# A convolution stage of a one-core Trainium2 kernel takes its images one after the other, in whole-row loads

## The chip, the cores and the metric

The kernel runs on one NeuronCore of a Trainium2 chip. Its engines run side by side and wait for one another through semaphores: TensorE (PE) multiplies matrices into PSUM, ScalarE (ACT) applies functions, VectorE (DVE) copies and takes statistics, GpSimd (POOL) does elementwise work, SyncE (SP) issues the DMA transfers between device memory and the on-chip SBUF, which 16 DMA engines carry. The metric is the device time of one execution in microseconds (us); what is compared is the median of several.

## The reference, cut to what matters

The input is 32 images of 96 channels, 56 x 56. Layer 0 is three convolutions, each with a batch norm whose mean and variance are taken over all images, so that each is complete only when its whole convolution is done:

```python
out = jax.nn.relu(batchnorm(conv(x, ternarize(w1)), g1, b1))
out = jax.nn.relu(batchnorm(conv(out, ternarize(w2), stride=1, pad=1, groups=planes), g2, b2))
out = batchnorm(conv(out, ternarize(w3)), g3, b3)
return out + x
```

`w1` takes 96 channels to 576, `w2` is a 3 x 3 filter for each of the 576, and `w3` takes 576 back to 96 at each pixel. Layer 1 (an attention with Fourier transforms and a feed-forward part in 8 bits) follows and is not touched. What matters here is the line with `w3`: at each of the 3136 pixels of an image a 96 x 576 matrix is multiplied with relu of the scaled second convolution, and mean and variance of the outcome are taken over everything.

## The kernel before

The program has stages, one after the other with a barrier between them: setup, statistics of the first convolution, first and second convolution (their outcome, `z2`, goes to device memory as `z2_scratch`, 576 x 3136 fp32 an image), the project stage, and the tokens stage with all of layer 1. The change is in the project stage alone, which turns `z2_scratch` into `z3_scratch` (96 x 3136 an image) and takes the third batch norm's statistics. The profile calls both scratch tensors `z_scratch`.

The project stage works on 16 pairs of images. The 576 channels are four blocks of 128 partitions and one of 64. The blocks of 128 of both images lie in `z2m` (128 partitions, image, block, pixel); the two blocks of 64 share `z2t`, the first image's on partitions 0 to 63, the second's on 64 to 127. Together they fill nine rows of 3136 fp32 in each partition; there is room for one pair, and each part is loaded again as soon as it has been used.

- SP (`project_dma`, `load_quarter`) loads by quarters of the pixels, 784 columns: for each image a DMA of 4 x 128 rows (L833) and one of 64 rows (L835). A quarter of the next pair is issued when `p_full` (the semaphore `conv3_done`) says that the last matmuls on that quarter are done. After the second and the fourth quarter it stores half of both images (L846). All of it goes through SP's queue in program order.
- ScalarE (`project_scalar`) applies the second batch norm and relu in place: for each quarter four activations of 128 x 784 an image (L865), and one for the shared 64-row blocks of both images (L868).
- TensorE (`project_tensor`) works in 8 chunks of 392 columns. In a chunk it does for each image four matmuls over 128 rows (L888), and then for each image the matmul over its 64 rows (L893), on the lower or the upper half of the array's rows. There are 8 PSUM banks; chunk `c` of image `m` uses bank `(2c+m) % 8`, and waits by `s_stat` (`z3_stats`) until VectorE has read what stood there. In the profile one fp32 matmul is two records.
- VectorE (`project_vector`) copies each bank to `z3` in SBUF (L912) and takes its statistics (L914). When all pairs are done, it aggregates the statistics (L929) and the tokens stage can begin.

Of the kernel before, what the change touches and what calls it, by code (L numbers as in the profile page):

```python
# [18 lines left out]
ACT = mybir.ActivationFunctionType  # L19
# [5 lines left out]
C = 96  # L25
PL = 576
GRP = 5
W = 56
TOK = W * W
# [14 lines left out]
QS = 7  # L44
QN = QS * W
NQ = TOK // QN
# [54 lines left out]
def build(nc, x4, cw1, g1, b1, cw2, g2, b2, cw3, g3, b3, aw1, bn1g, bn1b, bn1m, bn1v, ar, ai, arb, aib,  # L101
          aw2, bn2g, bn2b, bn2m, bn2v, fw1, fb1, fw2, fb2, t1_d, t4_d, g2_d, g3_d, ident_d, lane_d, out4):
    NB = x4.shape[0]
    NP = NB // 2
    COUNT = float(NB * TOK)
    x = x4.rearrange("b c h w -> b c (h w)")
    out = out4.rearrange("b c h w -> b c (h w)")
    z2_d = nc.dram_tensor("z2_scratch", (NB, UN, 2, 32, 4, 2 * QN), F32, kind="Internal").ap()
    z3_d = nc.dram_tensor("z3_scratch", (NB, C, TOK), F32, kind="Internal").ap()
# [5 lines left out]
    with keep:  # L115
        def sb(name, shape, dt=F32, ctx=keep):
            return ctx.enter_context(nc.sbuf_tensor(name, shape, dt))

        def sem(name, ctx=keep):
            return ctx.enter_context(nc.semaphore(name))  # L120
# [19 lines left out]
        w3T = sb("w3T", [128, GRP, C], ctx=early)  # L140
# [8 lines left out]
        s2 = sb("s2", [128, 2, GRP], ctx=early)  # L149
# [13 lines left out]
        st = ExitStack()  # L163
# [204 lines left out]
        st = ExitStack()  # L368
# [136 lines left out]
        st = ExitStack()  # L505
        with st:
# [28 lines left out]
            s_stat = sem("z2_stats", st)  # L535
# [270 lines left out]

        st = ExitStack()
        with st:
            QC = TOK // 4
            z2m = sb("z2m", [128, 2, 4, TOK], ctx=st)  # L810
            z2t = sb("z2t", [128, TOK], ctx=st)
            z3 = sb("z3", [C, 2, 2, 2, QC], ctx=st)
            stats = sb("stats3", [C, NP, 2, NQ * 6], ctx=st)
            mv = sb("mv3", [C, 2], ctx=st)
            gtmp = [sb(f"ptmp{k}", [C, 1], ctx=st) for k in range(2)]
            pps = [st.enter_context(nc.psum_tensor(f"pps{k}", [C, 512], F32)) for k in range(NQ)]
            ldm = [[sem(f"z2_loaded{q}_{m}", st) for m in range(2)] for q in range(4)]
            ldt = [sem(f"z2_last_loaded{q}", st) for q in range(4)]
            h2_ready = sem("h2_ready", st)
            p_full = sem("conv3_done", st)  # L820
            z3_ready = sem("z3_copied", st)
            s_stat = sem("z3_stats", st)
            stz = [sem(f"z3_stored{h}", st) for h in range(2)]
            s_ch = sem("project_chain", st)
            s_var = sem("bn3_var", st)
            s_std = sem("bn3_std", st)
            block = st.enter_context(nc.Block())

            def load_quarter(sp, i, q):
                cols = slice(q * QC, q * QC + QC)  # L830
                for m in range(2):
                    src = z2_d[2 * i + m].rearrange("u g c y x -> (u g c) (y x)")[:, cols]
                    sp.dma_start(z2m[:, m, :, cols], src[0:512, :].rearrange("(t p) x -> p t x", p=128)  # L833
                                 ).then_inc(ldm[q][m], 16)
                    sp.dma_start(z2t[64 * m:64 * m + 64, cols], src[512:576, :]).then_inc(ldt[q], 16)  # L835

            def project_dma(sp, i, more):
                for q in range(4):
                    if more:
                        sp.wait_ge(p_full, (i * 4 + q + 1) * 4)  # L840
                        load_quarter(sp, i + 1, q)
                    if q % 2 == 1:
                        sp.wait_ge(z3_ready, (i * 2 + q // 2 + 1) * 8)
                        for m in range(2):
                            to = z3_d[2 * i + m].rearrange("c (a h x) -> h c a x", a=2, h=2)[q // 2]
                            sp.dma_start(to, z3[:, q // 2, m, :, :]).then_inc(stz[q // 2], 16)  # L846

            @block.sync
            def _(sp):
                for q in range(4):  # L850
                    load_quarter(sp, 0, q)
                with sp.Fori(0, NP - 1) as i:
                    project_dma(sp, i, True)
                project_dma(sp, NP - 1, False)
                for h in range(2):
                    sp.wait_ge(stz[h], 32 * NP)

            def project_scalar(act, i):
                for q in range(4):
                    cols = slice(q * QC, q * QC + QC)  # L860
                    for m in range(2):
                        act.wait_ge(ldm[q][m], i * 16 + 16)
                        for t in range(4):
                            v = z2m[:, m, t, cols]
                            nc.scalar.activation(v, v, ACT.Relu, bias=s2[:, 1, t:t + 1], scale=s2[:, 0, t:t + 1]  # L865
                                                 ).then_inc(h2_ready, 1)
                    act.wait_ge(ldt[q], i * 32 + 32)
                    nc.scalar.activation(z2t[:, cols], z2t[:, cols], ACT.Relu, bias=s2[:, 1, 4:5], scale=s2[:, 0, 4:5]  # L868
                                         ).then_inc(h2_ready, 1)

            @block.scalar
            def _(act):
                with act.Fori(0, NP) as i:
                    project_scalar(act, i)
                act.wait_ge(s_var, 1)
                nc.scalar.activation(gtmp[0][:, :], gtmp[0][:, :], ACT.Sqrt).then_inc(s_std, 1)

            def project_tensor(pe, i):
                for c in range(NQ):
                    cols = slice(c * QN, c * QN + QN)  # L880
                    banks = [pps[(2 * c + m) % 8][:, 0:QN] for m in range(2)]
                    ready = (i * 4 + c // 2) * 9
                    for m in range(2):
                        if c % 2 == 0:
                            pe.wait_ge(h2_ready, ready + 4 * m + 4)
                        wait_count(pe, s_stat, (i * NQ + c) * 2 + m - 7)
                        for t in range(4):
                            nc.tensor.matmul(banks[m], w3T[:, t, :], z2m[:, m, t, cols], start=(t == 0), stop=False)  # L888
                    if c % 2 == 0:
                        pe.wait_ge(h2_ready, ready + 9)  # L890
                    for m in range(2):
                        half = slice(64 * m, 64 * m + 64)
                        nc.tensor.matmul(banks[m], w3T[half, 4, :], z2t[half, cols], start=False, stop=True  # L893
                                         ).then_inc(p_full, 1)

            @block.tensor
            def _(pe):
                project_tensor(pe, 0)
                with pe.Fori(1, NP) as i:
                    project_tensor(pe, i)  # L900

            def project_vector(dve, i):
                for c in range(NQ):
                    h, o = c // 4, c // 2 % 2
                    for m in range(2):
                        n = (i * NQ + c) * 2 + m + 1
                        bank = pps[(2 * c + m) % 8]
                        dve.wait_ge(p_full, n)
                        if c % 4 == 0 and m == 0:
                            wait_count(dve, stz[h], i * 32)  # L910
                        to = z3[:, h, m, c % 2, :].rearrange("p (a b) -> p a b", b=W)[:, o:o + 2 * QS - 1:2, :]
                        nc.vector.tensor_copy(to, bank[:, 0:QN].rearrange("p (a b) -> p a b", b=W)  # L912
                                              ).then_inc(z3_ready, 1)
                        nc.vector.bn_stats(stats[:, i, m, c * 6:c * 6 + 6], bank[:, 0:QN]).then_inc(s_stat, 1)  # L914
# [799 lines left out]
```

## Time and profile before

| | us |
|---|---|
| median of 3 runs (lowest to highest) | 5963.15 (5949.41 to 5972.06) |
| the profiled execution | 5949.41 |
| its span in the profile | 5947.6 |
| TensorE busy | 5426.3 (91%) |
| VectorE busy | 3628.5 (61%) |
| ScalarE busy | 3418.6 (57%) |
| GpSimd busy | 1708.1 (29%) |

The profiled execution is one of the three runs timed. The span goes from its first to its last instruction. In the slices of the page each digit is a fortieth of the span, 148.7 us, with the busy share in tenths (9 is 90% or more); PEclk is the clock that TensorE was granted, in tenths of 2.4 GHz. The project stage is about slices 15 to 20. The DMA rows count the core's 16 DMA engines. A group of instructions is named by its line in the kernel, its engine, and the tile it writes and reads; "busy" of matmuls is wider than their pace, since they overlap in the pipeline.

### The profile page before, as it was taken

How to read it: one execution, taken by the hardware profiler on the slowest of the kernel's cores; microseconds unless marked ns; L12 is line 12 of the kernel's file. 1: busy time of each engine (PE TensorE's matmuls, PEld its weight loads, DVE VectorE, ACT ScalarE, POOL GpSimd, SP SyncE). 2: the span in 40 equal slices, each digit the busy share in tenths (PEclk: the TensorE clock that was granted, in tenths of full speed). 3: DMA queues.
4: the chain of work that ended last, by engine and by line, in shares of the span. 5: the costliest groups of instructions: out<-in, count | busy, mean ns of one | idle time of the engine just before them, and what ended most of it. 6: DMA issues, size and time to landing. Idle time of an engine off the chain costs nothing.

```text
span 5947.6 us, 161991 instructions
## 1 busy us (share of the span) xinstructions
PE 5426.3 (91%) x59604; PEld 3538.5 (59%) x59604; DVE 3628.5 (61%) x6670; ACT 3418.6 (57%) x5674; POOL 1708.1 (29%) x964
## 2 busy tenths in 40 slices
PE   4979999999999969999868999999999999999996
PEld 4956565555555534444356666666667666666663
DVE  1046666666666643333327787777777778777775
ACT  2445555555555546666446666666666666666652
POOL 0047676667666600000011111111111111111100
PEclk9989999999999989999969999999989999889986
DMA  3646666666666579999846655655655665565551
GB/s 82 155 119 163 164 158 159 163 151 162 162 161 164 138 250 334 341 334 332 266 128 164 170 156 156 170 160 157 167 161 160 165 169 154 157 168 152 157 134 43
DMA packets 553255, 1042.04 MB, mean 175 GB/s; under 512 B 178512, under 2 KB 347280, under 8 KB 535888
## 3 DMA queue, kind: packets, MB, share of 16 engines
q1 hardware_dynamic: 552512, 1031.93, 62.6%
q8 instruction: 491, 8.04, 0.6%
q14 instruction: 252, 2.06, 0.1%
HBM read 552.39 MB, written 478.94 MB: 173 GB/s over the span
## 4 chain that ended last, share of the span: by engine, by line
PE 34%; issue 7%; DMA 3%; ACT 2%; DVE 2%; POOL 1%; SPq 1%; ACTq 0%; POOLq 0%; DVEq 0%
PE bank_w L1327 6%; PE bank_s L1336 4%; PE bank_x L1282 4%; PE bank_o L1307 3%; PE bank_l L1237 3%; PE bank_c L1290 3%; PE bank_c L1291 2%; PE bank_o L1318 2%; PE bank_c L1297 2%; POOL onat L1527 1%; PE bank_l L1264 1%; PE bank_x L1279 1%; DMA d<-c_scratch 1%; PE bank_l L1225 1%; ACT h L1400 1%
## 5 line engine op out<-in xcount | busy, mean ns | idle before, releaser
L718 POOL TENSOR_TENSOR hlo<-h,hhi 128x1682 f16<-128x1682 f32 x288 | 977.0, 3392 | 522.6 <-DVE hhi L749 522.6
L733 DVE BATCH_NORM_STATS2 stats<-z 128x392 f32 (+1 forms) x1152 | 597.0, 560 | 592.4 <-ACT z L670 553.6
L1519 POOL TENSOR_TENSOR y<-zin,x_tok 96x448 f32<-96x448 f32 x224 | 263.2, 1175 | 2207.2 <-ACT zin L1475 2160.2
L680 ACT ACTIVATE h<-c1ps,s 128x1512 f32<-128x1512 f32 x288 | 465.0, 1615 | 748.2 <-PE c1ps L596 748.2
L888 PE MATMUL pps<-z2m,w3T 128*96 128x392 f32 x2048 | 707.6, 499 | 13.9 <-ACT z2m L865 13.9
L617 PE MATMUL dwps<-hhi,taps 64*64 64x392 f16 x13824 | 699.1, 334 | 0.3 <-issue 0.3
L617 PE MATMUL dwps<-hlo,taps 64*64 64x392 f16 x13824 | 690.8, 330 | 2.6 <-issue 2.6
L865 ACT ACTIVATE z2m<-z2m,s 128x784 f32<-128x784 f32 x512 | 491.0, 1029 | 253.1 <-DMA z2m<-z_scratch 253.0
L1527 POOL TENSOR_TENSOR onat<-tb,o 96x448 f32<-96x448 f32 x224 | 242.7, 1084 | 1143.4 <-DVE o L1586 1143.4
L888 PEld LDWEIGHTS pps<-z2m,w3T 128*96 128x96 f32 x2048 | 324.8, 164 | 387.2 <-issue 367.6
L617 PEld LDWEIGHTS dwps<-hlo,taps 64*64 64x64 f16 x13824 | 408.4, 107 | 188.9 <-issue 8.7
L617 PEld LDWEIGHTS dwps<-hhi,taps 64*64 64x64 f16 x13824 | 385.1, 107 | 177.7 <-issue 4.7
L912 DVE COPY z<-pps 96x392 f32<-96x392 f32 x256 | 141.5, 553 | 564.3 <-PE pps L893 441.1
L596 PE MATMUL c1ps<-xhi,t1h 96*32 96x504 f16 (+1 forms) x4608 | 412.6, 348 | 72.5 <-issue 46.4
L1469 ACT ACTIVATE h<-bank_w,rt 112x192 f32<-112x192 f32 x896 | 325.9, 417 | 252.7 <-PE bank_s L1336 127.3
L1400 ACT ACTIVATE h<-bank_l 128x448 f16<-128x448 f32 x672 | 344.1, 544 | 198.9 <-PE bank_l L1264 196.4
L1327 PE MATMUL bank_w<-w1a,y 97*112 97x193 f32 x1792 | 425.0, 364 | 29.2 <-ACT h L1469 15.9
L1336 PE MATMUL bank_s<-h,t1c 112*128 112x192 f32 x1792 | 389.2, 341 | 5.2 <-ACT a L1462 5.2
L1327 PEld LDWEIGHTS bank_w<-w1a,y 97*112 97x112 f32 x1792 | 309.8, 195 | 114.5 <-ACT h L1469 75.5
L596 PE MATMUL c1ps<-xlo,t1h 96*32 96x504 f16 (+1 forms) x4608 | 374.2, 346 | 0.0
L1290 PE MATMUL bank_c<-w2p,zp 128*112 128x96 f32 x1856 | 350.7, 271 | 12.7 <-DVE cc L1648 12.7
L1548 DVE SCALAR_TENSOR_TENSOR s_plus<-bank_x,diag,d_minus 128x448 f32<-128x448 f32 (+2 forms) x384 | 245.2, 639 | 163.0 <-ACT d_minus L1385 162.5
(218 smaller groups left out, 10110.4 us busy)
## 6 DMA issues: line engine op xcount, KB each, us to landing
z_scratch<-z SPq DMA_DIRECT2D x1152, 196.0 KB, 3.2
z2m<-z_scratch SPq DMA_DIRECT2D x128, 1568.0 KB, 19.6
a_scratch<-a SPq DMA_DIRECT2D x224, 384.0 KB, 2.8
bt<-a_scratch SPq DMA_DIRECT2D x96, 672.0 KB, 8.1
c_scratch<-cc SPq DMA_DIRECT2D x128, 336.0 KB, 4.2
d<-c_scratch SPq DMA_DIRECT2D x128, 336.0 KB, 4.4
xa<-in_x_dram SPq DMA_DIRECT2D x32, 1176.0 KB, 7.3
xin<-in_x_dram SPq DMA_DIRECT2D x32, 1176.0 KB, 8.3
```

What stands on the lines that cost most here:

```text
L596: ins = nc.tensor.matmul(c1[32 * q:32 * q + 32, k, 0:cols], t1h[:, 64 * u + 32 * g:64 * u + 32 * g + 32], part[:, m, rows, :], start=(part ...
L617: ins = nc.tensor.matmul(dw[64 * j:64 * j + 64, r, g, 0:QN], taps[half, u, da, dx, :, :].rearrange("p y c -> p (y c)"), part[half, s, a0:a ...
L680: nc.scalar.activation(to, src, ACT.Relu, bias=s1[:, 1, u:u + 1], scale=s1[:, 0, u:u + 1]).then_inc(h_ready, 1)
L718: nc.gpsimd.tensor_tensor(to, h, hi, ALU.subtract).then_inc(lo_ready, 1)
L733: nc.vector.bn_stats(stats[:, i, v, at:at + 6], z2[:, v % 3, g, r, :]).then_inc(s_stat, 1)
L865: nc.scalar.activation(v, v, ACT.Relu, bias=s2[:, 1, t:t + 1], scale=s2[:, 0, t:t + 1]).then_inc(h2_ready, 1)
L888: nc.tensor.matmul(banks[m], w3T[:, t, :], z2m[:, m, t, cols], start=(t == 0), stop=False)
L1290: nc.tensor.matmul(o, zp[:, k1 // 8 % 2, k1 % 8, :], w2p[:, :], start=True, stop=False)
L1327: ins = nc.tensor.matmul(WB[0:TP, 0, e * (H + 1):(e + 1) * (H + 1)], y[:, par, 2 * g + e, :, :].rearrange("p a b -> p (a b)"), w1a[:, :], ...
L1336: ins = nc.tensor.matmul(SB[:, 0, e * H:e * H + H], t1c[:, 2 * g + e, :], h[:, g % 2, e * H:e * H + H], start=True, stop=True)
L1400: nc.scalar.activation(h16[:, c % 2, q, :], LL[k % 2][:, 0, 0:CH], ACT.Copy).then_inc(h16_done, 1)
L1469: nc.scalar.activation(h[:, g % 2, e * H:e * H + H], WB[0:TP, 0, e * (H + 1):e * (H + 1) + H], ACT.Relu, scale=rt[:, g % 2, e, :]).then_in ...
```

## The change

The loop over both images inside a chunk becomes a loop over images outside. In the new kernel:

- `z2m` and `z2t` become one tile `z2in` of nine slots of 3136 columns; `slot_of` puts block `t < 4` of image `m` in slot `5m + t`, and the 64-row blocks of both images in slot 4, on the partitions as before.
- `load_parts` loads one image of the next pair block by block, each DMA a whole block (128 x 3136, or 64 x 3136), when all 8 chunks of that image of the current pair are done. Each block has a semaphore of its own.
- ScalarE activates a whole block at a time, five an image (the 64-row block of each image by itself).
- TensorE waits for the five activations of an image and then does its 8 chunks: four matmuls over 128 rows, one over 64 rows, in bank `c`.
- An image is stored whole, by one DMA. `z3_scratch` has the same layout as before.

```diff
-            z2m = sb("z2m", [128, 2, 4, TOK], ctx=st)
-            z2t = sb("z2t", [128, TOK], ctx=st)
-            z3 = sb("z3", [C, 2, 2, 2, QC], ctx=st)
+            z2in = sb("z2in", [128, 9, TOK], ctx=st)
+            z3 = sb("z3", [C, 2, TOK], ctx=st)
...
+            def slot_of(m, t):
+
+                return (5 * m + t, 0, 128) if t < 4 else (4, 64 * m, 64 * m + 64)
+
+            def load_parts(sp, i, m):
+                for t in range(GRP):
+                    k, a, b = slot_of(m, t)
+                    src = z2_d[2 * i + m].rearrange("u g c y x -> (u g c) (y x)")[128 * t:128 * t + b - a, :]
+                    sp.dma_start(z2in[a:b, k, :], src).then_inc(ldz[GRP * m + t], 16)
+
+            def project_dma(sp, i, more):
                 for m in range(2):
...
+                    if more:
+                        sp.wait_ge(p_full, (i * 2 + m + 1) * NQ)
+                        load_parts(sp, i + 1, m)
+                    sp.wait_ge(z3_ready, (i * 2 + m + 1) * NQ)
+                    sp.dma_start(z3_d[2 * i + m], z3[:, m, :]).then_inc(stz[m], 16)
...
+                for m in range(2):
+                    for t in range(GRP):
+                        k, a, b = slot_of(m, t)
+                        act.wait_ge(ldz[GRP * m + t], i * 16 + 16)
+                        nc.scalar.activation(z2in[a:b, k, :], z2in[a:b, k, :], ACT.Relu, bias=s2[a:b, 1, t:t + 1],
+                                             scale=s2[a:b, 0, t:t + 1]).then_inc(h2_ready, 1)
...
             def project_tensor(pe, i):
-                for c in range(NQ):
-                    cols = slice(c * QN, c * QN + QN)
-                    banks = [pps[(2 * c + m) % 8][:, 0:QN] for m in range(2)]
-                    ready = (i * 4 + c // 2) * 9
-                    for m in range(2):
-                        if c % 2 == 0:
-                            pe.wait_ge(h2_ready, ready + 4 * m + 4)
-                        wait_count(pe, s_stat, (i * NQ + c) * 2 + m - 7)
+                for m in range(2):
+                    pe.wait_ge(h2_ready, i * (2 * GRP) + GRP * (m + 1))
+                    for c in range(NQ):
+                        wait_count(pe, s_stat, (i * 2 + m - 1) * NQ + c + 1)
+                        cols = slice(c * QN, c * QN + QN)
                         for t in range(4):
-                            nc.tensor.matmul(banks[m], w3T[:, t, :], z2m[:, m, t, cols], start=(t == 0), stop=False)
-                    if c % 2 == 0:
-                        pe.wait_ge(h2_ready, ready + 9)
-                    for m in range(2):
+                            nc.tensor.matmul(pps[c][:, 0:QN], w3T[:, t, :], z2in[:, 5 * m + t, cols],
+                                             start=(t == 0), stop=False)
                         half = slice(64 * m, 64 * m + 64)
-                        nc.tensor.matmul(banks[m], w3T[half, 4, :], z2t[half, cols], start=False, stop=True
-                                         ).then_inc(p_full, 1)
+                        nc.tensor.matmul(pps[c][:, 0:QN], w3T[half, 4, :], z2in[half, 4, cols],
+                                         start=False, stop=True).then_inc(p_full, 1)
```

VectorE's order follows: its loop over images goes outside too, with bank `c`, and a chunk fills the same rows of the image as before. Two places show how instructions move.

TensorE, the first two chunks of the stage before, each of both images: `pps0` to `pps3` are PSUM banks, `h2_ready` counts activations.

```order
L888 MATMUL pps0<-z2m,w3T 96x392 [waits h2_ready]
L888 MATMUL pps0<-z2m,w3T 96x392 x3
L888 MATMUL pps1<-z2m,w3T 96x392 [waits h2_ready]
L888 MATMUL pps1<-z2m,w3T 96x392 x3
L893 MATMUL pps0<-z2t,w3T 96x392 [waits h2_ready]
L893 MATMUL pps1<-z2t,w3T 96x392
L888 MATMUL pps2<-z2m,w3T 96x392 x4
L888 MATMUL pps3<-z2m,w3T 96x392 x4
L893 MATMUL pps2<-z2t,w3T 96x392
L893 MATMUL pps3<-z2t,w3T 96x392
```

And TensorE's first three chunks now, all of one image:

```order
L876 MATMUL pps0<-z2in,w3T 96x392 [waits h2_ready]
L876 MATMUL pps0<-z2in,w3T 96x392 x3
L879 MATMUL pps0<-z2in,w3T 96x392
L876 MATMUL pps1<-z2in,w3T 96x392 x4
L879 MATMUL pps1<-z2in,w3T 96x392
L876 MATMUL pps2<-z2in,w3T 96x392 x4
L879 MATMUL pps2<-z2in,w3T 96x392
```

Two 64-row matmuls (L893) stood side by side behind eight of 128 rows; now one (L879) stands behind four. The wait for activations is once an image.

SP's queue in the loop over pairs before, the first quarter of a turn (`conv3_done` counts finished chunks):

```order
L833 ISA [waits conv3_done]
L833 DMA z2m<-z2_scratch 128x4x784
L835 ISA
L835 DMA z2t<-z2_scratch 64x784
L833 ISA
L833 DMA z2m<-z2_scratch 128x4x784
L835 ISA
L835 DMA z2t<-z2_scratch 64x784
```

And SP's queue now, a whole half of a turn (`z3_copied` counts copied banks):

```order
L834 ISA [waits conv3_done]
L834 DMA z2in<-z2_scratch 128x3136
L834 ISA
L834 DMA z2in<-z2_scratch 128x3136
L834 ISA
L834 DMA z2in<-z2_scratch 128x3136
L834 ISA
L834 DMA z2in<-z2_scratch 128x3136
L834 ISA
L834 DMA z2in<-z2_scratch 64x3136
L842 ISA [waits z3_copied]
L842 DMA z3_scratch<-z3 96x3136
```

Four waits for TensorE a pair, each followed by the loads of a quarter of both images, become two, each followed by the loads of one image.

## Rows read from the trace of the kernel before

**Rows 1.** the page, 40 slices of the span: busy tenths, GB/s.

```profile
PE   4979999999999969999868999999999999999996
...
DMA  3646666666666579999846655655655665565551
GB/s 82 155 119 163 164 158 159 163 151 162 162 161 164 138 250 334 341 334 332 266 128 164 170 156 156 170 160 157 167 161 160 165 169 154 157 168 152 157 134 43
```

**Rows 2.** stretches: us, busy (records) by engine, clock, DMA share, GB/s.

```profile
core 0: us, PE busy (x) PEld busy (x) DVE busy (x) ACT busy (x) POOL busy (x), PEclk, DMA share, GB/s
2140.70:2946.00 805.30, 805.29 (x2560) 356.51 (x2560) 252.22 (x508) 546.77 (x572) 0.00 (x0) 1.00 1.01 329
```

**Rows 3.** order of time, TensorE: start, busy us, line, tile, records.

```profile
2312.65 5.51 PE L888 MATMUL pps<-z2m,w3T 128*96 128x392 f32 x16
2318.09 0.90 PE L893 MATMUL pps<-z2t,w3T 64*96 64x392 f32 x4
2318.92 5.51 PE L888 MATMUL pps<-z2m,w3T 128*96 128x392 f32 x16
...
2325.19 5.51 PE L888 MATMUL pps<-z2m,w3T 128*96 128x392 f32 x16
```

**Rows 4.** waits from 2140 to 2946: total, times, longest.

```profile
PE pps L888 <- ACT z2m L865: 13.9, 1, 13.9
ACT z2m L865 <- DMA z2m<-z_scratch: 244.7, 124, 4.5
DVE z L912 <- PE pps L893: 436.8, 105, 20.2
```

**Rows 5.** order of time, TensorE's weight loads of that chunk.

```profile
2312.65 0.24 PEld L888 LDWEIGHTS pps<-z2m,w3T 128*96 128x96 f32 x2 [0.58 <-issue]
2313.06 0.16 PEld L888 LDWEIGHTS pps<-z2m,w3T 128*96 128x96 f32 x1 [0.17 <-issue]
2313.39 0.16 PEld L888 LDWEIGHTS pps<-z2m,w3T 128*96 128x96 f32 x1 [0.17 <-issue]
```

**Rows 6.** the 64-row tile, until 2312.15, then 2312.2 to 2312.3.

```profile
L893 PE MATMUL pps<-z2t,w3T x2: 567/567/567, 2311.8 to 2311.8; 64*96 64x392 f32 x2
L893 PE MATMUL pps<-z2t,w3T x4: 489/528/567, 2311.8 to 2312.2; 64*96 64x392 f32 x4
```

**Rows 7.** order of time, VectorE: in the stage, then its end.

```profile
2312.75 0.56 DVE L912 COPY z<-pps 96x392 f32<-96x392 f32 x1 [4.29 <-PE pps L893]
...
2946.02 0.56 DVE L912 COPY z<-pps 96x392 f32<-96x392 f32 x1 [4.28 <-PE pps L893]
...
2948.04 7.08 DVE L929 BATCH_NORM_AGGREGATE mv<-stats 96x2 f32<-96x1536 f32 x1
```

**Rows 8.** stretches of 1 us in the first loads.

```profile
2139.00:2140.00 1.00, 0.00 (x0) 0.00 (x0) 0.00 (x0) 1.00 (x2) 0.00 (x0) 0.50 1.04 411
2141.00:2142.00 1.00, 1.00 (x2) 0.37 (x2) 0.00 (x0) 0.00 (x0) 0.00 (x0) 0.50 1.04 210
...
2151.00:2152.00 1.00, 1.00 (x4) 0.49 (x3) 0.72 (x2) 0.01 (x1) 0.00 (x0) 1.00 1.04 213
```

**Rows 9.** order of time, all engines, start of the stage.

```profile
2130.01 0.42 SPq L833 DMA_DIRECT2D z2m<-z_scratch  x1
...
2136.81 1.04 ACT L865 ACTIVATE z2m<-z2m,s 128x784 f32<-128x784 f32 x1 [8.38 <-DMA z2m<-z_scratch]
...
2140.70 8.17 PE L888 MATMUL pps<-z2m,w3T 128*96 128x392 f32 x16 [13.87 <-ACT z2m L865]
```

**Rows 10.** groups of ScalarE: records, busy us, mean ns.

```profile
L865 ACT ACTIVATE z2m<-z2m,s 128x784 f32<-128x784 f32 x512 | 491.0, 1029 | 253.1 <-DMA z2m<-z_scratch 253.0
L680 ACT ACTIVATE h<-c1ps,s 128x1512 f32<-128x1512 f32 x288 | 465.0, 1615 | 748.2 <-PE c1ps L596 748.2
```

**Rows 11.** DMA issues of the whole run: KB each, median us to landing.

```profile
xa<-in_x_dram SPq DMA_DIRECT2D x32, 1176.0 KB, 7.3
...
t1c<-table_t SPq DMA_DIRECT2D x1, 1568.0 KB, 8.8
```

More of the change, by code:

```diff
@@ L808, in build @@
         with st:
-            QC = TOK // 4
-            z2m = sb("z2m", [128, 2, 4, TOK], ctx=st)
-            z2t = sb("z2t", [128, TOK], ctx=st)
-            z3 = sb("z3", [C, 2, 2, 2, QC], ctx=st)
+            z2in = sb("z2in", [128, 9, TOK], ctx=st)
+            z3 = sb("z3", [C, 2, TOK], ctx=st)
             stats = sb("stats3", [C, NP, 2, NQ * 6], ctx=st)
@@ L816, in build @@
             pps = [st.enter_context(nc.psum_tensor(f"pps{k}", [C, 512], F32)) for k in range(NQ)]
-            ldm = [[sem(f"z2_loaded{q}_{m}", st) for m in range(2)] for q in range(4)]
-            ldt = [sem(f"z2_last_loaded{q}", st) for q in range(4)]
+            ldz = [sem(f"z2_loaded{k}", st) for k in range(2 * GRP)]
             h2_ready = sem("h2_ready", st)
@@ L822, in build @@
             s_stat = sem("z3_stats", st)
-            stz = [sem(f"z3_stored{h}", st) for h in range(2)]
+            stz = [sem(f"z3_stored{m}", st) for m in range(2)]
             s_ch = sem("project_chain", st)
@@ L827, in build @@
             block = st.enter_context(nc.Block())
-            def load_quarter(sp, i, q):
-                cols = slice(q * QC, q * QC + QC)
-                for m in range(2):
[L832 to L838, printed above, removed]
-                    if more:
[L840 to L843, printed above, removed]
-                        for m in range(2):
-                            to = z3_d[2 * i + m].rearrange("c (a h x) -> h c a x", a=2, h=2)[q // 2]
-                            sp.dma_start(to, z3[:, q // 2, m, :, :]).then_inc(stz[q // 2], 16)
+            def slot_of(m, t):
[6 more added lines that the diff above has]
+            def project_dma(sp, i, more):
+                for m in range(2):
+                    if more:
+                        sp.wait_ge(p_full, (i * 2 + m + 1) * NQ)
+                        load_parts(sp, i + 1, m)
+                    sp.wait_ge(z3_ready, (i * 2 + m + 1) * NQ)
+                    sp.dma_start(z3_d[2 * i + m], z3[:, m, :]).then_inc(stz[m], 16)
             @block.sync
             def _(sp):
-                for q in range(4):
-                    load_quarter(sp, 0, q)
+                for m in range(2):
+                    load_parts(sp, 0, m)
                 with sp.Fori(0, NP - 1) as i:
@@ L854, in _ @@
                 project_dma(sp, NP - 1, False)
-                for h in range(2):
-                    sp.wait_ge(stz[h], 32 * NP)
+                for m in range(2):
+                    sp.wait_ge(stz[m], 16 * NP)
             def project_scalar(act, i):
-                for q in range(4):
-                    cols = slice(q * QC, q * QC + QC)
-                    for m in range(2):
[L862 to L869, printed above, removed]
+                for m in range(2):
+                    for t in range(GRP):
[3 more added lines that the diff above has]
+                                             scale=s2[a:b, 0, t:t + 1]).then_inc(h2_ready, 1)
             @block.scalar
@@ L878, in project_tensor @@
             def project_tensor(pe, i):
-                for c in range(NQ):
-                    cols = slice(c * QN, c * QN + QN)
-                    banks = [pps[(2 * c + m) % 8][:, 0:QN] for m in range(2)]
-                    ready = (i * 4 + c // 2) * 9
-                    for m in range(2):
-                        if c % 2 == 0:
-                            pe.wait_ge(h2_ready, ready + 4 * m + 4)
-                        wait_count(pe, s_stat, (i * NQ + c) * 2 + m - 7)
+                for m in range(2):
+                    pe.wait_ge(h2_ready, i * (2 * GRP) + GRP * (m + 1))
+                    for c in range(NQ):
+                        wait_count(pe, s_stat, (i * 2 + m - 1) * NQ + c + 1)
+                        cols = slice(c * QN, c * QN + QN)
                         for t in range(4):
-                            nc.tensor.matmul(banks[m], w3T[:, t, :], z2m[:, m, t, cols], start=(t == 0), stop=False)
-                    if c % 2 == 0:
-                        pe.wait_ge(h2_ready, ready + 9)
-                    for m in range(2):
+                            nc.tensor.matmul(pps[c][:, 0:QN], w3T[:, t, :], z2in[:, 5 * m + t, cols],
+                                             start=(t == 0), stop=False)
                         half = slice(64 * m, 64 * m + 64)
-                        nc.tensor.matmul(banks[m], w3T[half, 4, :], z2t[half, cols], start=False, stop=True
-                                         ).then_inc(p_full, 1)
+                        nc.tensor.matmul(pps[c][:, 0:QN], w3T[half, 4, :], z2in[half, 4, cols],
+                                         start=False, stop=True).then_inc(p_full, 1)
             @block.tensor
@@ L902, in project_vector @@
             def project_vector(dve, i):
[L903 to L907, printed above, removed]
+                for m in range(2):
+                    wait_count(dve, stz[m], i * 16)
+                    for c in range(NQ):
+                        n = (i * 2 + m) * NQ + c + 1
                         dve.wait_ge(p_full, n)
[L909 to L912, printed above, removed]
+                        r0 = 2 * QS * (2 * (c % 2) + c // 4) + c // 2 % 2
+                        to = z3[:, m, :].rearrange("p (a b) -> p a b", b=W)[:, r0:r0 + 2 * QS - 1:2, :]
+                        nc.vector.tensor_copy(to, pps[c][:, 0:QN].rearrange("p (a b) -> p a b", b=W)
                                               ).then_inc(z3_ready, 1)
-                        nc.vector.bn_stats(stats[:, i, m, c * 6:c * 6 + 6], bank[:, 0:QN]).then_inc(s_stat, 1)
+                        nc.vector.bn_stats(stats[:, i, m, c * 6:c * 6 + 6], pps[c][:, 0:QN]).then_inc(s_stat, 1)
             @block.vector
```

## Prediction

> **What bounds the kernel now.** I read the busy slices first [rows 1]. The change touches the slices of the third batch norm's convolution alone (here the project stage), where TensorE shows 9 tenths and the DMA engines 9 tenths with 334 GB/s. Two things look full, so the question is which one sets the pace. The stretches [rows 2] say when the stage runs: loads from 2130.0, matmuls from 2140.70 to 2946.0 us, and in these 805.3 us TensorE is busy for 805.29 us with 2,560 records at a granted clock of 1.00. A busy TensorE can still be a slow one, so I looked at its regularity [rows 3]: 16 records of 128 rows begin at 2312.65, 4 records of 64 rows at 2318.09, the next 16 at 2318.92, and again 16 at 2325.19. Each chunk of both images takes 6.27 us, to the hundredth. An engine fed late would not be that even. The waits [rows 4] agree: for TensorE there is one in the whole stage, the 13.9 us before its first matmul. ScalarE waits 244.7 us for loads and VectorE 436.8 us for TensorE. So TensorE bounds the stage: 8 chunks x 6.27 = 50.2 us a pair of images, 16 pairs = 803 us, and 2.7 us more because the first 16 records took 8.17 us, the first of them at a granted clock of 0.50, 1.2 GHz, after the idle time before the stage, where later ones take 5.51 [rows 3, 8, 9]. The DMA engines carry 16.86 MB a pair (14.45 loaded, 2.41 stored), which over 50.2 us is 336 GB/s. They just keep up.
>
> **What a chunk is made of.** The 128-row records come every 0.33 us, weight load to weight load, except after a switch of row height: then 0.41 passes (2312.65 to 2313.06) [rows 5]. The pace is the 392 columns twice at 2.4 GHz, 0.327, and I read 0.329. With 16 starts, 0.41 + 14 x 0.329 puts the last at 2317.67, so 0.42 passes to the first 64-row record. The four 64-row records take 0.83 to the next 128-row one [rows 3]. They are not four in a row: two run from 2311.8 and are alone until 2312.2, then the other two join or follow [rows 6]. An fp32 matmul is two records. VectorE's copy of the first image's bank starts only at the end of the second wave (2312.75) [rows 7], so a wave holds one record of each image, one on array rows 0 to 63 and the other on 64 to 127. The two images' last group costs what one would.
>
> **The change part by part.** *TensorE's order.* Before, a chunk is both images: 8 matmuls of 128 rows, then the two of 64 rows side by side. Now a chunk is one image: 4 and 1. Counts of matmuls and columns stay, but (a) the 64-row matmul has no partner, and (b) the row height switches 32 times a pair instead of 16. One chunk of one image: 8 records of 128 rows are 0.41 + 6 x 0.329 + 0.42 = 2.80 us, then two 64-row records one after the other, 0.41 + 0.42 = 0.83 us, together 3.63 us where half of 6.27 = 3.14 stood. With 256 such chunks: 929.3 us, and 2.7 for the low clock at the start, 932.0 against 805.3, **+126.7 us**. No trace row has a lone 64-row pair, so bounds: if neither switch nor exposed weight load cost anything, 10 x 0.329 = 3.29 us; if each switch also waited for the matmul before it to end (0.49 us, the record's own length [rows 6]), 2.38 + 0.49 + 0.41 + 0.49 = 3.77 us. I take 3.63, which copies the intervals seen.
>
> A sentence on the rule behind it: the Trainium skill, TensorEngine Tiling (Array Packing), Key Properties, says that changing the tiling mode, and not just the tile, drains the engine. The trace shows 0.42 us where 0.33 stands between equal records [rows 3, 5], so a switch has a price here, but smaller than a full drain to the record's end would have; by the rule taken at its word the chunk is the 3.77 above.
>
> *Loads.* Before, a load is a quarter of the columns of an image (four blocks of 128 rows in one DMA) and a small one of 64 rows; now it is a whole block of 128 x 3136, five a turn. Bytes are the same. What is new: an image's buffer is free only when all its 8 chunks are done, and its first chunk waits for all 5 loads and 5 activations. The work of one buffer in a row is thus loads, last activation, 8 chunks. Loads: from the first issue (2130.01) to the first activation (2136.81) 6.8 us for 1.6 MB [rows 9]; every further 1.6 MB at the 411 GB/s of [rows 8] is 3.9 to 4.0 us; the 64-row load has 0.8 MB, and the slices between the 128-row loads, in which those of 64 rows pass, show 210 to 213 GB/s [rows 8], so 3.8 us. Together 6.8 + 3 x 4.0 + 3.8 = 22.6 us. The activation of 128 x 784 takes 1.03 us, the one of 1512 columns 1.62 [rows 10], that is 0.80 ns a column more, so 3136 columns take 1.03 + 2352 x 0.80 ns = 2.9 us (4.1 as four of 784; less than 2.9 would change nothing). The buffer is ready 22.6 + 2.9 + 0.1 = 25.6 us after it is freed. Meanwhile TensorE works on the other image for 8 x 3.63 = 29.0 us. So the load is hidden with 3.4 us to spare, **0 us**; if that cover is gone, each us of delay beyond it costs 16 us in the sum. SP issues the store of a finished image behind its 5 loads and nobody waits for it within the turn: VectorE needs it a pair later, TensorE's banks are freed by statistics 29 us old.
>
> The 64-row load is the one place where row height costs the DMA engines. The Trainium skill, SBUF — State Buffer, on the DMA port swizzle, has 64 adjacent partitions reach only 8 of the 16 ports, some 218 GB/s; the trace agrees with 210. Were it not so, the buffer would be ready 1.8 us sooner and the sum unchanged.
>
> DMA time a pair: 2 x (3 x 4.0 + 4.0 + 3.8) for loads and 2 x 4.0 for stores (taken from the whole-image load of 96 rows, 7.3 us to landing less the same 2.8 us of start [rows 11]), 47.6 us of 58.1. ScalarE: 10 x 2.9 = 29 us. VectorE: as before, about 16 us for 32 instructions. None decides.
>
> *Start and end.* Before, TensorE starts when an eighth of the first pair is there, 10.7 us after the first issue. Now it needs the whole first image: 25.6 us, **+14.9 us**. At the end two banks were copied and measured after the last matmul, 2.0 us [rows 7]; now one, **-1.0 us**. The last store of 1.2 MB runs beside the 7.1 us aggregation as before.
>
> **Sum.** 126.7 + 14.9 - 1.0 = +140.6 us on the profiled execution's 5949.4 us, 6090. That execution is the fastest of the three; the median is 13.7 above it. I forecast the median: 5963.2 + 140.6 = **6104 us**.
>
> **Rivals.**
> 1. *The switches are free* and a lone 64-row matmul goes at the normal pace: 3.29 to 3.46 us a chunk. 52.6 us a pair at the low end, still above the buffer's 25.6 + 26.3 = 51.9. Sum 842.2 + 2.7 - 805.3 + 13.9 = +54, 6017 us, up to 6061 at 3.46. For it: the pipeline runs even within one height. Against: both transitions show 0.41 and 0.42 in every chunk.
> 2. *The loads become the bound.* Rows of 12.5 KB might pass slower than those of 3 KB. The nearest row is the table load of 112 x 14 KB, 8.8 us to landing [rows 11], (8.8 - 2.8) for 1.61 MB, 268 GB/s. At that rate 16.86 MB need 62.9 us a pair, 4.8 above 58.1: +77, and the first image lands 7 us later: 6188 us. Against: the image loads of 96 rows of 12.5 KB land in 7.3 us, near the 6.8 in which 128 rows of 3 KB pieces are there [rows 9, 11], so long rows as such cost little.
> 3. *Not slower:* the lone 64-row matmul hides under its neighbours, since half the array's rows are idle and the next chunk goes to another bank. Then a chunk is 8 x 0.329 = 2.63 us, TensorE needs 42 us a pair, and the DMA engines set 47.6: 16 x (47.6 - 50.2) + 13.9 = -28 us, 5935. It decides below 3.08 us a chunk. Against: the next matmul wants all 128 rows, also those in use; the rows show no 128-row record begun while a 64-row one streams.
>
> **How the numbers follow.** The forecast 0.70 (its own range 6061 to 6140, from 3.46 to 3.77 us a chunk), switches free 0.13, loads 0.12, hidden 0.03, and 0.02 for what I don't see. The range 6040 to 6145 takes in half of the first rival and leaves out the second. About 0.5% (30 us) is what a measurement of this kernel can tell from no change. Only the third rival and the unseen reach it: faster 0.02, same 0.03, slower 0.95.
>
> **What would show it.** In the profile after: TensorE busy without waits in the stage, 3.63 us from one chunk's first 128-row record to the next; the stage's matmuls over 932 us; the 64-row records one after the other, never two at once; the DMA share at about 0.8 with idle gaps of a few us before each image's loads; ScalarE's last activation of an image some 3 us ahead of the first chunk that needs it; the first matmul 25.6 us after the first load. The forecast is wrong if TensorE waits for ScalarE at each image (rival 2), if chunks take under 3.46 us, or if the clock falls inside the stage.

## The result, and the profile after

The changed kernel takes 6112.6 us in the median (6098.3 to 6120.1, four runs) against 5962.7 for the kernel before (5949.4 to 5972.1). The ratio of the runs is 1.025, 95% interval 1.022 to 1.028: slower by 150 us, where 141 were forecast and 6104 us for the whole.

The page of the profile after: its span, and TensorE and the DMA engines in 40 slices:

```profile
span 6099.5 us, 160963 instructions
PE   4989999999999689999958999999999999999986
...
DMA  3646666666666577777735565556555655655551
GB/s 87 154 118 164 163 153 168 157 159 165 159 162 151 130 279 290 278 296 297 290 119 147 154 173 157 154 163 168 160 153 163 170 158 151 168 162 158 157 136 42
```

Against [rows 1] TensorE still shows 9 tenths in slices 16 to 20, but the DMA engines fell from 9 tenths to 7, and from 332 to 341 GB/s to 278 to 297. The same bytes pass in more time. The stage from its first matmul to its last, then a steady stretch (us, busy and records by engine, clock, DMA share, GB/s):

```profile
2151.60:3083.90 932.30, 932.24 (x2560) 375.56 (x2560) 265.68 (x510) 464.90 (x155) 0.00 (x0) 1.00 0.75 278
2300.00:2700.00 400.00, 400.00 (x1103) 161.32 (x1102) 115.30 (x222) 207.43 (x70) 0.00 (x0) 1.00 0.79 294
```

This answers [rows 2]: again 2,560 records, again no gap, again a clock of 1.00, and 932.3 us instead of 805.3. A row that says "100% busy" twice hides 127 us. The length of the stage shows it, and in a stretch of fixed length the count of records: 1,103 in 400 us, where the kernel before has 1,277:

```profile
2300.00:2700.00 400.00, 400.00 (x1277) 177.57 (x1276) 127.10 (x256) 274.06 (x287) 0.00 (x0) 1.00 1.03 336
```

TensorE and its order of time after (start, busy us, records):

```profile
2502.19 0.90 PE L879 MATMUL pps<-z2in,w3T 64*96 64x392 f32 x2
2503.02 2.87 PE L876 MATMUL pps<-z2in,w3T 128*96 128x392 f32 x8
2505.82 0.90 PE L879 MATMUL pps<-z2in,w3T 64*96 64x392 f32 x2
2506.65 2.87 PE L876 MATMUL pps<-z2in,w3T 128*96 128x392 f32 x8
2509.45 0.90 PE L879 MATMUL pps<-z2in,w3T 64*96 64x392 f32 x2
```

From 2503.02 to 2506.65 is 3.63 us for one chunk of one image; half of a chunk was 3.14 [rows 3]. Two 64-row records take 0.83 us, exactly what four took. The tile's answer for the stretches until 2502.3 and until 2502.65 shows why:

```profile
L879 PE MATMUL pps<-z2in,w3T x1: 567/567/567, 2502.2 to 2502.2; 64*96 64x392 f32 x1
...
L879 PE MATMUL pps<-z2in,w3T x2: 489/528/567, 2502.2 to 2502.6; 64*96 64x392 f32 x2
```

One record runs alone in each of the two waves in which two ran before [rows 6]. The loads after: SP's issue of an image's loads, ScalarE's last activations of that image, SP's next issue (order of time):

```profile
2503.27 2.83 SPq L834 DMA_DIRECT2D z2in<-z_scratch  x5
...
2522.25 3.00 ACT L859 ACTIVATE z2in<-z2in,s 128x3136 f32<-128x3136 f32 x1 [2.06 <-DMA z2in<-z_scratch]
...
2525.73 2.99 ACT L859 ACTIVATE z2in<-z2in,s 64x3136 f32<-64x3136 f32 x1 [0.47 <-DMA z2in<-z_scratch]
...
2532.34 2.89 SPq L834 DMA_DIRECT2D z2in<-z_scratch  x5
```

The image freed at about 2503.1 is ready at 2528.7, and TensorE takes it up when the other image is done, at 2532.06. That is 3.3 us to spare in this image; read in the same way for 25 images of the stage, the spare time lies between 2.6 and 4.2 us. TensorE's waits in the stage are one:

```profile
PE pps L876 <- ACT z2in L859: 29.9, 1, 29.9
```

It is the wait before the first matmul: TensorE idles for 29.9 us where it idled for 13.9 [rows 4], and the stage starts 26.7 us after its first load instead of 10.7 [rows 9].

**Where the 150 us are.** I take as the stage the time from its first load's issue to the issue of `t1c`, the first load of the tokens stage. It was 2130.0 to 2960.4, 830.4 us, and is 2124.9 to 3097.4, 972.5 us: +142.1. The rest of the 151.9 us between the two profiled executions is 5.1 us less ahead of the stage and 14.9 more behind it, in code that is the same. In the ten traces of this study the part behind the stage took between 2967.7 and 3012.3 us, and its length goes with TensorE's mean granted clock in it: 2967.7 to 2988.2 us in the four traces with 0.89, the kernel before among them, and 2992.7 to 3012.3 in the six with 0.88, among them the changed kernel. So I read the 14.9 us as scatter of the executions. But the four traces of the changed kernel and its variants are all among those six, so it is not shown that none of it is the change's. I compare kernels below by the stage in the trace, one trace each, which takes out that scatter, and give the ratio of the whole beside it.

| kernel | stage, us | against before | ratio of the whole (95%) |
|---|---|---|---|
| before | 830.4 | | 1 |
| changed | 972.5 | +142.1 | 1.025 (1.022 to 1.028) |
| before_unpaired | 962.6 | +132.2 | 1.021 (1.016 to 1.026) |
| before_same_half | 913.3 | +82.9 | 1.011 (1.006 to 1.016) |
| before_group2 | 827.2 | -3.2 | 1.001 (0.999 to 1.004) |
| after_group2 | 927.8 | +97.4 | 1.016 (1.011 to 1.021) |
| after_late1 | 989.8 | +159.4 | one run |
| after_late2 | 1145.4 | +315.0 | one run |
| before_group2_tail | 809.3 | -21.1 | 0.997 (0.995 to 0.999) |
| before_group4_tail | 800.5 | -29.9 | 0.995 (0.993 to 0.997) |

### The profile page after: what moved, and what is told of

It reads as the page before. It is cut to its first block and busy times, and to the rows that moved or that the text cites. A ratio compares the mean times of both kernels' runs of the same rounds, so it can differ in the third digit from the quotient of the medians.

```text
span 6099.5 us, 160963 instructions
## 1 busy us (share of the span) xinstructions
PE 5570.4 (91%) x59604; PEld 3566.1 (58%) x59604; DVE 3643.2 (60%) x6670; ACT 3347.3 (55%) x5258; POOL 1705.3 (28%) x964
## 5 line engine op out<-in xcount | busy, mean ns | idle before, releaser
L876 PE MATMUL pps<-z2in,w3T 128*96 128x392 f32 x2048 | 738.4, 503 | 29.9 <-ACT z2in L859 29.9
L859 ACT ACTIVATE z2in<-z2in,s 128x3136 f32<-128x3136 f32 (+1 forms) x160 | 479.9, 3000 | 448.4 <-DMA z2in<-z_scratch 448.3
L876 PEld LDWEIGHTS pps<-z2in,w3T 128*96 128x96 f32 x2048 | 313.8, 163 | 435.6 <-issue 405.6
L596 PE MATMUL c1ps<-xhi,t1h 96*32 96x504 f16 (+1 forms) x4608 | 411.6, 347 | 70.8 <-issue 44.7
```

The costliest lines, as they stand in the source:

```text
L596: ins = nc.tensor.matmul(c1[32 * q:32 * q + 32, k, 0:cols], t1h[:, 64 * u + 32 * g:64 * u + 32 * g + 32], part[:, m, rows, :], start=(part ...
L859: nc.scalar.activation(z2in[a:b, k, :], z2in[a:b, k, :], ACT.Relu, bias=s2[a:b, 1, t:t + 1], scale=s2[a:b, 0, t:t + 1]).then_inc(h2_ready, 1)
L876: nc.tensor.matmul(pps[c][:, 0:QN], w3T[:, t, :], z2in[:, 5 * m + t, cols], start=(t == 0), stop=False)
```

## The experiments

My theory: TensorE's order alone makes the loss, in two parts, the missing partner of each 64-row matmul and the doubled switches of row height, and the coarse loads cost only the start. The main rival: the loads and the coarse hand-over of buffers.

### TensorE's new order with the old loads (before_unpaired)

```diff
+                    if c % 2 == 0:
+                        pe.wait_ge(h2_ready, ready + 9)
                     for m in range(2):
-                        if c % 2 == 0:
-                            pe.wait_ge(h2_ready, ready + 4 * m + 4)
...
-                    if c % 2 == 0:
-                        pe.wait_ge(h2_ready, ready + 9)
-                    for m in range(2):
                         half = slice(64 * m, 64 * m + 64)
                         nc.tensor.matmul(banks[m], w3T[half, 4, :], z2t[half, cols], start=False, stop=True
```

> The kernel before, with its loads, stores and activations unchanged; in each chunk TensorE does the first image's four 128-row matmuls and its 64-row one, then the second image's. Theory (the whole loss but the start is TensorE's order: a lone 64-row matmul, and twice the switches of row height): 7.26 us a chunk of both images instead of 6.27, 58.1 us a pair, +127 us, and some 6 us more at the start since the first chunk now waits for both images' activations; about 6095 us. Rival (the whole-row loads and the coarse buffers cost it, the order of matmuls is nearly free): 5963 to 5975 us.

Measured: stage 962.6 us, +132.2; ratio 1.021. The order of time of TensorE, and the same 400 us stretch as above:

```profile
2302.64 2.87 PE L888 MATMUL pps<-z2m,w3T 128*96 128x392 f32 x8
2305.44 0.90 PE L890 MATMUL pps<-z2t,w3T 64*96 64x392 f32 x2
2306.27 2.88 PE L888 MATMUL pps<-z2m,w3T 128*96 128x392 f32 x8
...
2300.00:2700.00 400.00, 400.00 (x1103) 161.28 (x1102) 114.78 (x221) 236.06 (x247) 0.00 (x0) 1.00 0.85 292
```

3.63 us a chunk and 1,103 records in 400 us, both as in the changed kernel. The loss is there with the old loads, so the rival falls: of the +132.2 us, 6.5 are a longer wait before the first matmul (20.4 us against 13.9), and the rest lies in TensorE's matmuls in their new order. The two kernels also answer what whole-row loads do to the DMA engines at equal pace: their share is 0.85 with quarters and 0.79 with whole rows. They save some 3.5 us of DMA time a pair, in a stage that does not wait for it.

### The partner alone (before_same_half)

```diff
-                        half = slice(64 * m, 64 * m + 64)
+                        half = slice(0, 64)
```

> The kernel before, but the second image's 64-row matmul reads the first image's 64 rows, on the same half of the array (its output leaves out the second image's last 64 channels). Switches of row height stay as before, only the side-by-side run of the two goes. Theory: four 64-row records one after the other, 0.41 + 2 x 0.33 + 0.42 = 1.49 us instead of 0.83, 6.93 us a chunk, 128 x 0.66 = +84 us, about 6047 us. Rival (the pair did not run side by side, and only the number of switches counts): no change, 5963 us.

Measured: stage 913.3 us, +82.9 (84 expected); ratio 1.011. The 64-row weight loads and the next 128-row ones, in order of time:

```profile
2308.12 0.24 PEld L893 LDWEIGHTS pps<-z2t,w3T 64*96 64x96 f32 x2 [0.59 <-issue]
2308.53 0.16 PEld L893 LDWEIGHTS pps<-z2t,w3T 64*96 64x96 f32 x1 [0.17 <-issue]
2308.86 0.16 PEld L893 LDWEIGHTS pps<-z2t,w3T 64*96 64x96 f32 x1 [0.17 <-issue]
2309.60 0.24 PEld L888 LDWEIGHTS pps<-z2m,w3T 128*96 128x96 f32 x2 [0.58 <-issue]
```

With both images' rows on one half of the array the four records stand in a row, 1.48 us instead of 0.83. The switches are as many as before. So 83 us of the loss are the partner's. If nothing else is in TensorE's 127, the rest, some 44, is the switches', which the next run measures by itself.

### Fewer switches without a partner (after_group2)

```diff
-                    for c in range(NQ):
+                    for g in range(NQ // 2):
+                        cs = range(g * 2, g * 2 + 2)
+                        for c in cs:
...
+                        for c in cs:
+                            nc.tensor.matmul(pps[c][:, 0:QN], w3T[half, 4, :], z2in[half, 4, c * QN:c * QN + QN],
+                                             start=False, stop=True).then_inc(p_full, 1)
```

> The changed kernel, but the 64-row matmuls of two chunks of an image stand together behind their eight 128-row ones: half the switches, no partner. Theory: 5.44 + 1.49 = 6.93 us for two chunks instead of 7.26, 128 x 0.33 = -42 us against the changed kernel, about 6070 us. Rival (switches are free and the whole loss is the missing partner): 6112 us.

Measured: stage 927.8 us, 44.7 under the changed kernel's (42 expected); the whole 6051.3 us, ratio 1.016 to the kernel before. TensorE:

```profile
2303.24 5.51 PE L878 MATMUL pps<-z2in,w3T 128*96 128x392 f32 x16
2308.68 1.55 PE L881 MATMUL pps<-z2in,w3T 64*96 64x392 f32 x4
2310.17 5.51 PE L878 MATMUL pps<-z2in,w3T 128*96 128x392 f32 x16
```

6.93 us for two chunks where two took 7.26. The switches have a price apart from the partner, 0.33 us for a way there and back: 8 of these a pair went, 128 in all, and 128 x 0.33 = 42. The two parts, each measured by itself, add up: 82.9 + 44.7 = 127.6 us, where TensorE's matmuls took 127.0 us longer (932.3 against 805.3). With 16.0 us more at the start and 0.9 less at the end this is the stage's +142.1.

### The same idea in the kernel before (before_group2)

```diff
-                for c in range(NQ):
+                for g in range(NQ // 2):
+                    cs = range(g * 2, g * 2 + 2)
+                    for c in cs:
...
+                    pe.wait_ge(h2_ready, (i * 4 + cs[-1] // 2) * 9 + 9)
+                    for c in cs:
+                        cols = slice(c * QN, c * QN + QN)
+                        for m in range(2):
+                            half = slice(64 * m, 64 * m + 64)
+                            nc.tensor.matmul(pps[(2 * c + m) % 8][:, 0:QN], w3T[half, 4, :], z2t[half, cols],
+                                             start=False, stop=True).then_inc(p_full, 1)
```

> The kernel before, but the 128-row matmuls of two chunks (both images, four banks) are done first and then their four 64-row ones: half as many switches, still side by side. Theory (a switch costs about 0.17 us in and out together): a quarter takes 10.70 + 1.49 = 12.19 us instead of 12.54, 48.8 us a pair, 64 x 0.35 = -22 us, about 5940 us. Rival (the DMA engines are at their limit in the kernel before, 1.03 share): no gain, 5960 us or more.

Measured: stage 827.2 us, only 3.2 under before, and a ratio of 1.001 (0.999 to 1.004): no gain that can be told. The theory missed here and the rival held. TensorE:

```profile
2502.29 10.77 PE L889 MATMUL pps<-z2m,w3T 128*96 128x392 f32 x32
2512.99 1.56 PE L896 MATMUL pps<-z2t,w3T 64*96 64x392 f32 x8
2514.48 2.87 PE L889 MATMUL pps<-z2m,w3T 128*96 128x392 f32 x8
2517.94 8.14 PE L889 MATMUL pps<-z2m,w3T 128*96 128x392 f32 x24 [0.59 <-ACT z2m L865]
...
2300.00:2700.00 400.00, 392.52 (x1278) 181.57 (x1279) 124.13 (x256) 275.01 (x289) 0.00 (x0) 1.00 1.03 338
```

Where it does not wait, a quarter takes 12.19 us, as worked out. But now TensorE waits in between: after the start 14 times for activations, which wait for loads, 9.9 us in all, and four times for VectorE's statistics, 2.1 us. The DMA share is 1.03 and 338 GB/s, hardly more than the 336 of the kernel before. From its first matmul (2137.2) to its last (2935.7) are 798.5 us, 49.9 a pair where TensorE alone would take 48.8. I read 49.9 as about what the DMA engines need with the loads of before; the next two runs test it. The kernel before ran at 50.2, so it was bound by TensorE with some 0.3 us a pair to spare.

### One load for the two 64-row blocks (before_group2_tail, before_group4_tail)

Each 64-row load touches one half of the partitions. If both images' last 64 channels lie side by side in device memory, one DMA of 128 rows loads them. The first kernel has the grouping of before_group2 besides; the second groups four chunks.

```diff
+    z2t_d = nc.dram_tensor("z2t_scratch", (NP, 2, 2, 32, 4, 2 * QN), F32, kind="Internal").ap()
...
-                    dst = z2_d[2 * i + v // UN, v % UN, :, :, q, :].rearrange("g c x -> c g x")
+                    to = z2_d[2 * i + v // UN, v % UN] if v % UN < UN - 1 else z2t_d[i, v // UN]
+                    dst = to[:, :, q, :].rearrange("g c x -> c g x")
...
-                    sp.dma_start(z2t[64 * m:64 * m + 64, cols], src[512:576, :]).then_inc(ldt[q], 16)
+                sp.dma_start(z2t[:, cols], z2t_d[i].rearrange("m g c y x -> (m g c) (y x)")[:, cols]
+                             ).then_inc(ldt[q], 16)
...
-                    act.wait_ge(ldt[q], i * 32 + 32)
+                    act.wait_ge(ldt[q], i * 16 + 16)
```

> The kernel before with its 64-row matmuls grouped over two chunks as in before_group2, and the last 64 channels of a pair kept together in device memory, so that one DMA of 128 rows loads what two of 64 rows did. Theory (before_group2 won only 3 us since the DMA engines took 49.9 us a pair, part of it because 64-row loads pass at 210 GB/s): the loads need about 4 us a pair less, TensorE's 12.19 us a quarter decides, the stage goes from 830.4 to about 808 us, the whole to about 0.37% under the kernel before. Rival (the limit is the bytes from device memory, not the row height): the stage stays at 827 us.

> The same with the 64-row matmuls of four chunks together (all eight banks). Theory: 21.2 + 2.8 = 24.0 us for half a pair, 48.1 us a pair, the stage about 797 us, 0.55% under the kernel before. Rival (banks are freed too late, or the loads, now released twice a pair instead of four times, become the bound): 50 us a pair or more, a stage of 827 us or longer, with waits of TensorE at each half.

Measured: stages of 809.3 and 800.5 us (808 and 797 expected); ratios of the whole 0.997 (0.995 to 0.999) and 0.995 (0.993 to 0.997). The steady stretch of the first kernel, then of the second:

```profile
2300.00:2700.00 400.00, 400.00 (x1314) 187.41 (x1313) 125.53 (x260) 283.68 (x298) 0.00 (x0) 1.00 0.93 347
```

```profile
2300.00:2700.00 400.00, 400.00 (x1334) 193.00 (x1334) 123.86 (x259) 289.79 (x304) 0.00 (x0) 1.00 0.91 351
...
2312.98 2.88 PE L899 MATMUL pps<-z2t,w3T 64*96 64x392 f32 x16
2315.78 14.39 PE L892 MATMUL pps<-z2m,w3T 128*96 128x392 f32 x43
...
2337.02 2.88 PE L899 MATMUL pps<-z2t,w3T 64*96 64x392 f32 x16
```

TensorE is busy without gaps again, at 1,314 and 1,334 records instead of 1,277, and the DMA share fell from 1.03 to 0.93 and 0.91 while more GB/s pass. So the loads did hold before_group2 up. The edit makes the 64-row loads taller and also halves their number; which of the two counts was not tested apart. From 2312.98 to 2337.02 is half a pair in 24.04 us. With 0.995 the second is the fastest kernel of the study, by half a per cent, and computes all of the reference. In both kernels the stage's first load is issued later than in the other traces (2137.1 and 2134.6 us against 2124.9 to 2131.4). Whether the stores to the new tensor cost that was not tested; the ratio of the whole has it in it.

### How much cover the loads have (after_late1, after_late2)

```diff
-                        sp.wait_ge(p_full, (i * 2 + m + 1) * NQ)
+                        sp.wait_ge(p_full, (i * 2 + m + 1) * NQ + 2)
```

(`+ 1` in the first.)

> The changed kernel, but the loads for an image are issued only when TensorE has also done 1 chunk of the other image (3.63 us later). Theory (the loads are covered with 3.4 us to spare, by the trace of the changed kernel): the buffer comes 0.2 us too late, the stage grows by 3 us from its 972.5 and TensorE shows waits of a few tenths at each image. Rival (the loads already hold TensorE up somewhere that the profile hides): the stage grows by 16 x 3.6 = 58 us.

> The same with 2 chunks (7.26 us later). Theory: 3.9 us a pair beyond the cover, once a pair since both buffers wait in turn, 15 x 3.9 = +58 us, a stage of about 1030 us. Rival (each image of a pair pays by itself): 30 x 3.9 = +116 us, 1090 us. Rival (loads are never a bound): 972 us.

Measured: stages of 989.8 us (+17.3 on the changed kernel's) and 1145.4 us (+172.9). TensorE's 128-row matmuls in the first, with the idle time before them and its causes, and then who waited for activations, with the number of times:

```profile
L876 PE MATMUL pps<-z2in,w3T 128*96 128x392 f32 x2048 | 739.8, 504 | 44.7 <-ACT z2in L859 44.6
...
  PE pps L876: 44.6, 16
```

Less the start's 31.3 us these are 15 waits with 13.3 us in all, at about half of the images. The start itself is 1.3 us later, and behind one of the waits eight records take 4.56 us instead of 2.87, at a lower granted clock, 1.7 us more; that makes 16.3 of the 17.3. The theory had 3 us and was too low, as it took the same 3.4 us to spare for each image: with 2.6 to 4.2, a delay of 3.63 us exceeds what some images have and not what others have. The rival's 58 us is far above. With twice the delay, waits come at every image (order of time, then two stretches; the granted clock is the third field from the right):

```profile
2498.15 0.90 PE L879 MATMUL pps<-z2in,w3T 64*96 64x392 f32 x2
2502.46 4.56 PE L876 MATMUL pps<-z2in,w3T 128*96 128x392 f32 x8 [3.41 <-ACT z2in L859]
2506.95 0.90 PE L879 MATMUL pps<-z2in,w3T 64*96 64x392 f32 x2
...
2502.00:2505.00 3.00, 2.54 (x5) 1.27 (x6) 0.00 (x0) 0.30 (x1) 0.00 (x0) 0.65 0.00 0
2508.00:2511.00 3.00, 3.00 (x10) 1.24 (x9) 0.93 (x2) 0.00 (x0) 0.00 (x0) 1.00 0.00 0
```

A wait of 3.4 us, and then eight records in 4.56 us that take 2.87 at the full clock, since the granted clock is 0.65 in the first 3 us. The same two rows as above for the whole of this kernel:

```profile
L876 PE MATMUL pps<-z2in,w3T 128*96 128x392 f32 x2048 | 791.2, 532 | 146.7 <-ACT z2in L859 146.7
...
  PE pps L876: 146.7, 31
```

Less the start's 30.3 us these are 30 waits with 116.4 us, 3.9 us an image. The first chunk behind a wait takes up to 3.0 us more than 3.63, most often 1.7, and together 54 us. With 0.4 us at the start that is 171 of the 172.9 us. My theory named a cost once a pair, and that was wrong: the issue hangs on the other image's progress, so each image has its own delay. The rival that each image pays by itself (+116 us, 1090) had the waits right, but neither had the clock.

## Why the prediction was right, and where its steps missed

- **TensorE bounds the stage.** Right, and closer than the rows let see: by before_group2 the DMA engines were only some 0.3 us a pair behind it.
- **3.63 us a chunk.** Right to the hundredth, 932.3 us of matmuls where 932.0 were worked out. Both ends of its bounds (3.29 and 3.77) are ruled out. That a wave of 64-row records held one record of each image, inferred from when VectorE's copy began, is shown by before_same_half.
- **The switch.** after_group2 shows 0.33 us for there and back. Waiting for each last record's end would make it 0.48 (3.77 - 3.29). The Trainium skill, TensorEngine Tiling (Array Packing), Key Properties, says that a change of the tiling mode drains the engine; the trace agrees that a switch costs time, with 0.33 us, less than such a full wait.
- **Loads hidden with 3.4 us to spare.** Right: 3.3 in the image shown, 2.6 to 4.2 over the stage, and no wait behind the first. But the price that I set on delay beyond the cover, 16 us for each us, did not hold for the delay of after_late2, which was paid at each image, 30 times, and with the clock on top. For loads that are slower from the buffer's release on, the price once a pair was not tested.
- **The start.** +14.9 forecast, +16.0 in the trace (26.7 us against 10.7). The last activation began 23.7 us after the first issue, and 22.6 were worked out. The short steps are the last two: from the third activation to the fourth 4.9 us instead of 4.0, and from there to the 64-row block's 4.7 instead of 3.8; the first three took back 0.7. The fourth and fifth activation, and stretches of this start in the changed kernel:

```profile
2143.89 3.00 ACT L859 ACTIVATE z2in<-z2in,s 128x3136 f32<-128x3136 f32 x1 [1.86 <-DMA z2in<-z_scratch]
2148.60 3.00 ACT L859 ACTIVATE z2in<-z2in,s 64x3136 f32<-64x3136 f32 x1 [1.71 <-DMA z2in<-z_scratch]
...
2138.00:2140.00 2.00, 0.00 (x0) 0.00 (x0) 0.00 (x0) 1.24 (x2) 0.00 (x0) 0.50 1.04 445
2143.00:2145.00 2.00, 0.00 (x0) 0.00 (x0) 0.00 (x0) 1.11 (x1) 0.00 (x0) 0.50 1.11 226
2145.00:2147.00 2.00, 0.00 (x0) 0.00 (x0) 0.00 (x0) 1.89 (x1) 0.00 (x0) 0.50 1.01 163
```

  The whole rows of 128 partitions pass at 445 GB/s, faster than the 411 of [rows 8], the 64-row block at 226 and then 163, in the mean slower than 210. The end was -1.0 us forecast and is -0.9 (13.5 us from the last matmul to `t1c`, 14.4 before).
- **DMA time.** 47.6 us a pair forecast, with 4.0 us for each store; by its own source, 7.3 less 2.8 [rows 11], a store is 4.5, and the sum 48.6. A share of 0.79 of 58.1 is 45.9, and nothing in the forecast time hung on it. For the kernel before I had only said that the engines just keep up; before_group2 put a number to it, about 49.9.
- **The rival of slow long rows** fell: 12.5 KB rows pass at least as fast as pieces of 3 KB. The rivals of free switches and of a hidden 64-row matmul fell with the 3.63.
- **The whole.** Stage +142.1 against +140.6; the 150 of the medians has some 8 us more, outside the stage and in code that the change doesn't touch, which scatters by more than that between executions. That 6104 came as near as 9 us to 6112.6 is in part luck.

## What to carry to other kernels

When an engine is shown as 100% busy, count its records in a fixed stretch, and look which of them start together: a reordering that keeps every instruction can still lose what ran side by side. Half-height matmuls want a partner on the other half of the array, and want to stand together so that the row height switches seldom. Before making the bounding engine faster, find by how much the next one trails it; here it was 0.3 us a pair, and the gain came only when the half-height loads were joined too.

## What the runs showed of the hardware that I had not expected

- A switch of row height there and back costs about 0.33 us (2 x 3.63 - 6.93). It shows in the weight loads: the first load of a new height begins together with its record [rows 3, 5], and 0.41 us pass to the next record instead of 0.33.
- A load into 64 partitions next to each other passed at 163 to 226 GB/s, where loads into 128 passed at 411 to 445. Joining the two of a pair into one took the DMA share from 1.03 at 338 GB/s to 0.93 at 347. The Trainium skill, SBUF — State Buffer, on the DMA port swizzle, gives each half of the partitions 8 of the 16 ports; the trace agrees, with about half the rate for each such load.
- In after_late2 the records behind 29 of the 30 waits, those of 3.0 to 5.6 us, lost 1.4 to 3.0 us, the granted clock having fallen towards the 1.2 GHz level (0.65 in the first 3 us behind the wait shown). In after_late1 the same happened behind a wait of 1.5 us (0.64 and 0.51 in the next two stretches of 2 us), and the clock stayed at 1.00 behind one of 2.5, so the length of the last wait alone does not tell. The waits of up to 1.3 us in before_group2 left it at 1.00.
